# Last edge layer: two bias adds move from TensorE matmuls with a row of ones to DVE

## What was changed

The matmul of a row of ones with the query bias goes, and DVE adds the bias in place to `ps_w` in block 0, slot 0, after the query matmuls; ScalarE's square waits for this add (`s_qb`) and no more for the matmuls. The matmul of ones with the projection's bias goes too, and DVE adds that bias to `X` ahead of its wait for the projection. Both biases are loaded broadcast over the 125 partitions. The matmuls left now start their accumulation themselves.

```diff
-    DVE_STEPS, ACT_STEPS = 4, 1
+    DVE_STEPS, ACT_STEPS = 5, 1
...
     def dve(self, dve, ch, pos, slot, g, last):
         m = self.m
-        if (pos, slot) == (0, 1) and g is not None:
+        if (pos, slot) == (0, 0) and g is not None:
+            dve.wait_ge(self.s_q, g + 1)
+            q = self.ps_w.rearrange("p (a d) -> p a d", a=2)
+            dve.tensor_tensor(q, q, self.rows[:, 0, :].unsqueeze(1).to_broadcast([P, 2, D]), ALU.add
+                              ).then_inc(self.s_qb, 1)
+        elif (pos, slot) == (0, 1) and g is not None:
...
         elif (pos, slot) == (1, 2):
             if last is not None:
+                x = m.X[:, bass.ds(2 * last, 2), :]
+                ch.link(dve.tensor_tensor(x, x, self.rows[:, 1, :].unsqueeze(1).to_broadcast([P, 2, D]), ALU.add))
                 dve.wait_ge(self.s_o, last + 1)
-                x = m.X[:, bass.ds(2 * last, 2), :]
                 dve.tensor_tensor(x, x, self.ps_y[0:P, 0:2 * D].rearrange("p (a d) -> p a d", a=2), ALU.add
                                   ).then_inc(self.s_x, 1)
...
-                pe.matmul(self.ps_w[:], m.ones[0:1, 0:P], self.rows[0:1, :], start=True, stop=False,
-                          skip_group_check=True)
                 for a in range(2):
                     for k in range(2):
-                        mm = pe.matmul(self.ps_w[:, a * D:(a + 1) * D], self.xT[:, a, k, :], self.wq[:, k, :], start=False,
-                                       stop=(k == 1), skip_group_check=True)
+                        mm = pe.matmul(self.ps_w[:, a * D:(a + 1) * D], self.xT[:, a, k, :], self.wq[:, k, :],
+                                       start=(k == 0), stop=(k == 1))
                 mm.then_inc(self.s_q, 1)
...
-                pe.matmul(self.ps_y[0:P, 0:2 * D], m.ones[32:33, 0:P], self.rows[32:33, :], start=True, stop=False,
-                          skip_group_check=True)
                 for a in range(2):
                     for j in range(2):
                         mm = pe.matmul(self.ps_y[0:P, a * D:(a + 1) * D], self.y[:, j, a * P:(a + 1) * P],
-                                       self.wproj[:, j, :], start=False, stop=(j == 1), skip_group_check=True)
+                                       self.wproj[:, j, :], start=(j == 0), stop=(j == 1))
                 mm.then_inc(self.s_o, 1)
...
-                act.wait_ge(self.s_q, g + 1)
+                act.wait_ge(self.s_qb, g + 1)
                 act.activation(self.sq[:], self.ps_w[:], ACT.Square).then_inc(self.s_sq, 1)
```

More of the change, by code:

```diff
@@ L2326, in __init__ @@
             m.sem("ar_" + n) for n in ("xn", "fill", "ev", "ed", "q", "sq", "n", "rn"))
-        (self.s_qn, self.s_dup, self.s_pr, self.s_qd, self.s_y, self.s_o, self.s_x) = (
-            m.sem("ar_" + n) for n in ("qn", "dup", "pr", "qd", "y", "o", "x"))
+        (self.s_qb, self.s_qn, self.s_dup, self.s_pr, self.s_qd, self.s_y, self.s_o, self.s_x) = (
+            m.sem("ar_" + n) for n in ("qb", "qn", "dup", "pr", "qd", "y", "o", "x"))
         self.ps_f = [st.enter_context(nc.psum_tensor(f"ar_pf{b}", [128, 512], F32)) for b in range(2)]
@@ L3119, in sb2 @@
                 return st2.enter_context(nc.sbuf_tensor(name, shape, dt))
-            wq, wproj, qrow = sb2("wq", [128, 2, D]), sb2("wproj", [128, 2, D]), sb2("qrow", [64, 2 * D])
+            wq, wproj, qrow = sb2("wq", [128, 2, D]), sb2("wproj", [128, 2, D]), sb2("qrow", [P, 2, D])
             gain = sb2("gain", [P, 2 * H1])
@@ L3128, in block1 @@
                 bqkv = a["L1_mix_bqkv"].rearrange("(o d) -> o d", o=1)
-                bproj = a["L1_mix_bproj"].rearrange("(o d) -> o d", o=1)
                 temp = a["L1_mix_temperature"].rearrange("a h b c -> (a h b c)")
@@ L3132, in block1 @@
                          (wq[:], kmaj(a["qkv1_t"])[:, :, 0:D]), (wproj[:], kmaj(a["proj1_t"]))]
-                for x in range(2):
-                    pairs += [(qrow[0:1, x * D:(x + 1) * D], bqkv[:, 0:D]), (qrow[32:33, x * D:(x + 1) * D], bproj),
-                              (gain[:, x * H1:(x + 1) * H1], bcast(temp, P))]
+                pairs += [(qrow[:, 0, :], bcast(a["L1_mix_bqkv"][0:D], P)), (qrow[:, 1, :], bcast(a["L1_mix_bproj"], P))]
+                pairs += [(gain[:, x * H1:(x + 1) * H1], bcast(temp, P)) for x in range(2)]
                 load(nc, m, "w3", pairs)
```

## The computation

```python
xn = _layernorm(x, axis=-1)
x = x + _L1_gnn_ref(xn, edge_index, ...) + _L1_mix_ref(xn[None], L1_mix_Wqkv, L1_mix_bqkv, ...)[0]

def _L1_mix_ref(x, Wqkv, bqkv, Wproj, bproj, temperature):
    ...
    qkv = (x @ Wqkv.T + bqkv).reshape(B, N, 3, H, D)       # H = 8 heads of D = 32
    qkv = jnp.transpose(qkv, (2, 0, 3, 1, 4))
    q, k, v = (qkv[0], qkv[1], qkv[2])
    q = q * scale
    ...
    qn = _normalize(q) * (scale * temperature)
    ...
    y = A * jnp.einsum('bhni,bhnj,bhije->bhne', qn, qn, kv_mod) + scale ** 2 * Bc * jnp.einsum('bhnd,bhde->bhne', qn, kv) + scale ** 4 * Cc * vsum
    y_norm, y = (y[..., :1], y[..., 1:])
    y = y / y_norm
    out = jnp.transpose(y, (0, 2, 1, 3)).reshape(B, N, H * D)
    return out @ Wproj.T + bproj
```

## Where the time went without the edit

| what | value |
|---|---|
| median of 3 runs | 7436.61 us |
| the profiled execution's own time | 7414.94 us |
| its span | 7412.8 us |
| TensorE busy in the span | 4858.0 us (66%) |
| VectorE (DVE) busy | 4517.9 us (61%) |
| stretch 5300 to 5800 us (inside the edge layer): TensorE busy | 409.61 us |
| the same: DVE / ScalarE / GpSimd busy | 291.58 / 169.52 / 253.86 us |
| the same: granted TensorE clock | 0.81 of full |

### Profiler output for the unedited kernel

One profiled execution on the slowest core, in us unless ns is written; L12 is line 12 of the kernel. 1 busy time (PEld: TensorE's weight loads), 2 busy tenths in 40 slices (PEclk: granted clock), 3 DMA queues, 4 the chain that ended last, 5 costly groups with the idle time before them and its releaser, 6 DMA issues. The chain is left out here.

```text
span 7412.8 us, 100575 instructions
## 1 busy us (share of the span) xinstructions
PE 4858.0 (66%) x24188; PEld 3607.7 (49%) x24188; DVE 4517.9 (61%) x11156; ACT 1849.7 (25%) x4757; POOL 3612.4 (49%) x2957
## 2 busy tenths in 40 slices
PE   4647666662167667653279578688888888881298
PEld 2446666552056566552168333355555555551156
DVE  5457878772177787873533466555555555555784
ACT  0213222230022222221122122233333333330022
POOL 0368888873788888866000200445555554535300
PEclk8856666665566666665589889788887888885598
DMA  6134444441144444430000100355555555543101
GB/s 206 31 89 107 104 104 108 106 93 27 35 106 106 102 104 106 105 78 19 15 0 0 39 8 0 82 139 140 139 142 139 142 140 137 141 110 81 44 0 41
DMA packets 983338, 632.53 MB, mean 85 GB/s; under 512 B 758396, under 2 KB 893636, under 8 KB 983249
## 3 DMA queue, kind: packets, MB, share of 16 engines
q1 hardware_dynamic: 461461, 251.57, 13.6%
q0 software_dynamic: 208768, 184.76, 11.5%
q10 hardware_dynamic: 313020, 195.24, 9.9%
HBM read 408.11 MB, written 219.99 MB: 85 GB/s over the span
## 5 line engine op out<-in xcount | busy, mean ns | idle before, releaser
L947 POOL DMA_INDIRECT e_gt<-tl,srcT x1600 | 2017.6, 1261 | 498.6 <-issue 483.1
L1236 POOL DMA_INDIRECT e_gt<-th,srcT x800 | 975.5, 1219 | 909.0 <-PE e_po L1380 689.0
L1073 PE MATMUL e_pa<-e_er,e_same 125*125 125x64 f32 x3200 | 511.7, 330 | 111.9 <-DVE e_same L989 111.9
L1073 PEld LDWEIGHTS e_pa<-e_er,e_same 125*125 125x125 f32 x3200 | 510.3, 249 | 132.2 <-DVE e_same L989 112.8
L1098 PE MATMUL e_po<-e_vals,e_same 125*125 125x68 f32 x3200 | 538.3, 332 | 0.0
L1098 PEld LDWEIGHTS e_po<-e_vals,e_same 125*125 125x125 f32 x3200 | 508.5, 245 | 24.1 <-issue 1.8
L1380 PE MATMUL e_po<-e_gt,e_same 125*125 125x264 f32 x1600 | 505.7, 448 | 13.6 <-ACT e_out L1417 5.2
L609 POOL DMA_INDIRECT edge_rows<-tb_own,tb_slot x100 | 121.0, 1210 | 807.4 <-DVE tb_tab L521 475.0
L1141 ACT ACTIVATE e_out<-e_po 125x272 f32<-125x272 f32 x400 | 157.6, 394 | 1090.2 <-PE e_po L1098 1075.4
L989 DVE TENSOR_SCALAR e_same<-e_dstb,dstT 125x125 f32<-125x125 int32 x1600 | 392.0, 352 | 17.6 <-DMA e_er<-edge_rows 15.5
L2542 ACT ACTIVATE ar_fT<-ar_pf 128x500 f32<-128x500 f32 x400 | 219.8, 585 | 698.6 <-PE ar_pf L2444 698.4
(11 more groups left out here) (567 smaller groups left out, 10679.0 us busy)
## 6 DMA issues: line engine op xcount, KB each, us to landing
e_dstb<-in_dst_dram SPq DMA_DIRECT2D x300, 437.5 KB
pieces<-e_out ACTq DMA_DIRECT2D x100, 952.0 KB
pieces<-e_out ACTq DMA_DIRECT2D x200, 252.0 KB
e_er<-edge_rows SPq DMA_DIRECT2D x200, 224.0 KB
e_gt<-tl,srcT POOLq DMA_INDIRECT x1600, 3.0
edge_rows<-zero ACTq DMA_DIRECT2D x25, 1000.0 KB, 21.1
e_dstb<-in_dst_dram SPq DMA_DIRECT2D x300, 50.8 KB
e_gt<-th,srcT POOLq DMA_INDIRECT x800
```

The source lines that it names most:

```text
L947: pool.indirect_dma_start(out=gt[k % GB][:, c, :], out_offset=None, in_=table, in_offset=bass.IndirectOffsetOnAxis(ap=m.srcT[:, k * CB + c ...
L1073: mm = pe.matmul(ps_a[:, c * rw:(c + 1) * rw], same[x.g][:, c, :], er[x.b][:, c, :], start=True, stop=True)
L1236: pool.indirect_dma_start(out=gt[k % GB][:, c, :], out_offset=None, in_=table, in_offset=bass.IndirectOffsetOnAxis(ap=m.srcT[:, k * CB + c ...
```

## A guess before measuring

TensorE, fed by DVE, was taken to set the pace; 3.3 us lost less 2.0 saved gave 1.3 us a trip, about 32 us over 25 trips, taken as 26 for the clock: 7462 us, range 7415 to 7495.

## On the chip

Slower: a run takes 1.6% more time than it did.

| kernel | median | range | ratio to before, 95% interval |
|---|---|---|---|
| before, beside it | 7433.73 us | 7425.97 to 7436.71 | 1 |
| changed | 7549.73 us | 7539.99 to 7553.38 | 1.0156 [1.0138, 1.0173] |

The change costs 116 us. 7462 us (7415 to 7495) had been predicted: the direction is right and the size is not.

A forecast was written before the change was run, and what follows sets the result against it.

The forecast's parts named there:

- TensorE paces the loop with DVE: Last edge layer: TensorE mostly sets the pace, DVE hands it inputs, and a delay at a hand-over reaches the next block.
- the projection's bias pair: Projection's bias matmuls, on the path: the pair takes 2.07 us, so removing it gives 2.0 us a trip.
- the added `X` += bias: DVE's new add to X, about 0.69 us, was said to fall where DVE has slack.
- the query add at its place: Block 0: logits wait for query matmuls and add; maxima start near 5991.4 instead of 5987.43, 3.3 us a trip remaining.
- The sum without any effect of the clock: Per trip 3.3 - 2.0 = 1.3 us more, about 32 us over 25 trips.
- the term for the clock: Granted clock only 0.81 in this stretch; with less TensorE work and longer rests some time returns, so 26 us was taken.
- The strongest way named to the other side: Clock rises with lighter load, or block 1's waits leave 1 us of 3.3 against 2.0 saved: about 7412 us; faster 0.22.
- Block 1's waits: In block 1, waits might swallow part of the delay, leaving only 1 us of the 3.3 against 2.0 saved.

## Looking back

### Why the prediction was right in direction and wrong in size

The main cause: DVE's wait for the query matmuls stands ahead of block 0's logits and weighing, which TensorE needs next. This opens a gap of 3.46 us in TensorE's work in each trip, and with the gap the granted clock falls to 1.2 GHz for about half of the block's 16 us (7.7 us in the median trip). The same wait put alone into the kernel before, with no add at all, made it 192 us slower (7624.21 us); the changed kernel with wait and add behind the comparisons took 7360.9 us, 71 us less than the kernel before; and the changed kernel with TensorE kept busy in the gap by 8 matmuls of constants, in otherwise the same order, lost 36 us instead of 116 us (7451.58 us, beside 7415.65 us of the kernel before in the same series).

Point by point:

- That TensorE paces the loop with DVE, and that the projection's bias pair (2.07 us in a trip at half clock) was on its path: right. About 50 us were forecast for the 25 groups, and with this bias alone moved the kernel was 48 us faster (ratio 0.9937 [0.9916, 0.9958]). That the size fits so well is partly luck: block 1, where the pair stood, became 3.0 us shorter and block 2 became 1.1 us longer, as the stretches at half clock moved.
- That the added `X` += bias (0.68 us) falls in DVE's slack: in line with the same run, which contains this add and lost nothing by it.
- That the query add at its place puts logits, weighing, comparisons and maxima behind the query matmuls, 3.3 us a trip net: right in mechanism and near in size. From the start of TensorE's work on the queries to block 0's transpose the trace has 5.36 us against 2.88 us, 2.5 us more with the bias pair's 1.1 us already gone. With the gap filled by the 8 matmuls, block 0 was another 0.5 us longer than in the kernel before (13.36 against 12.85 us in the median trip, of which 1.3 us at half clock), 3.0 us together.
- The sum without any effect of the clock, 3.3 - 2.0 = 1.3 us a trip or 32 us: near. The kernel with the gap filled by the 8 matmuls measures 36 us (ratio 1.0045 [1.0029, 1.0062]), and its half clock is near that of the kernel before: 30.6 us a trip against 28.9 us.
- The step that failed is the term for the clock: "some of it may come back, since the granted clock stands at only 0.81 in this stretch and TensorE gets less work and longer rests", which took the 32 us down to 26 us. It went the other way. Over 5300 to 5800 us the clock fell to 0.76, because a rest of 3.46 us in the one block that had run at the full clock put 7.7 us of it at half in the median trip. This term is +80 us (116 - 36), 3.2 us a trip, and not -6 us; it is more than twice the whole forecast sum.
- The sign of this term was also visible before: in the kernel before, each of the other three blocks starts with a rest of TensorE (3.62, 2.63 and 5.16 us in the median trip, just ahead of the transpose L1366) and has 10.2, 9.6 and 10.7 us at half clock, about half of its length, while block 0, which has no rest, has none in the median trip and at most 0.5 us.

Two stretches of the kernel before show this for block 1; the first is in the rest, the second begins 1.37 us behind the first transpose after it. The columns are: stretch and its length, then the busy time and count of PE, PEld, DVE, ACT and POOL, then the granted clock (1.00 is 2.4 GHz, 0.50 is 1.2 GHz), the DMA share and GB/s.

```profile
5997.32:5999.22 1.90, 0.00 (x0) 0.00 (x0) 1.90 (x2) 1.24 (x3) 1.53 (x2) 1.00 0.99 278
...
6001.12:6003.02 1.90, 1.90 (x10) 1.90 (x11) 1.80 (x8) 0.00 (x0) 1.60 (x2) 0.50 0.88 233
```

The clock is at 1.00 in the rest itself, when it helps nobody, and at 0.50 soon after the work has resumed. The Trainium skill, page "TensorE: Matmul & The Clock Gate", section "HAM oscillation — how this bites in real kernels", tells of a matmul kernel in which each wait for data throttles the engine again, so that every burst starts cold. By that rule a new rest lowers the clock; the trace agrees, with 1.00 ahead of the gap and 0.54 over the 7 us that begin 1.93 us behind it. In the trip of the changed kernel measured here, though, the work did not start cold: the first 1.93 us behind the gap were still at 0.90.

The strongest way named to the other side, a clock that rises with the lighter load (about 7412 us), did not happen. Block 1's waits did not swallow the delay either: TensorE's rest ahead of it is 3.62 us in the median trip of every kernel.

The 80 us can be laid on the blocks. By the means over the trips (the first two left out) a trip takes 76.8 us in the kernel before, 81.9 us in the changed one and 78.5 us with the gap filled by the 8 matmuls, and of these 28.9, 39.0 and 30.6 us are at half clock. Of the 3.4 us between the last two kernels block 0 has 3.1 us and block 2 has 1.1 us, while blocks 1 and 3 are 0.5 and 0.3 us shorter in the changed kernel.

What stays open: why in every second trip of the changed kernel block 2 is 25.8 us long and not 23.5 us, while block 1 is shorter there (17.3 against 18.7 us); no run was made to separate these. With DVE's wait alone in the kernel before, block 0 had 10.2 us at half clock in the median trip where the changed kernel has 7.7 us, and no run explains this.

### What to carry to other kernels

An engine works its program in order: before work is moved to an idle one, look at what stands behind the new wait in its program and who needs that next. DVE had the time here (5.74 us idle in block 0 of one trip of the kernel before), but only behind the logits, the weighing and the comparisons; the same wait and add some lines later turn +116 us into -71 us. Where TensorE would get a new rest of some microseconds in a stretch that has none, add to the rest itself what the following work costs at half clock, and read that cost from the stretches behind the rests that are already there: here it was 3.2 us a trip beside a rest of 3.46 us.

### What the runs showed that had not been expected

More work on TensorE made the kernel faster. With 8 useless matmuls in each gap (16 instructions, 3.40 us) the kernel took 36 us more than the one before instead of 116 us; with 14 (28 instructions, 5.83 us, which put block 0's transpose off by 2.0 us) it still took 45 us less than the changed kernel (7504.95 against 7549.73 us): block 0 was 3.7 us shorter than in the changed kernel by the means over the trips, and that outweighs the 2.0 us of delay.

A matmul that multiplies a row of ones, one partition deep, costs about what its columns cost: two instructions of 512 columns each took 1.12 us at the full clock and 2.07 us at half, beside 1.99 us at the full clock for the eight of the queries, which are 128 partitions deep and have 256 columns each. Two such bias matmuls for each of 25 groups were worth 71 us of the kernel, once DVE took them at the right place: 48 us with the projection's alone moved, and 23 us more with the queries' too (7383.86 against 7360.9 us).
